# Attention with the exponential in the copy of the turned scores, sums as matrix products, and work by halves of 8 heads

### What is the reference?

```
x = x + xattn(layernorm(x), ctx, ctx, mask)          # x 2 x 1024 x 256, ctx 2 x 64 x 256
x = x + moe_ffn(layernorm(x))

xattn:  q = x wq.T, k = ctx wk.T, v = ctx wv.T, 16 heads of 16
        att = softmax(where(mask, q k.T / 4, -inf)); out = (att v) wo.T
moe_ffn: top 2 of 8 experts by softmax(x w_router.T), their two weights scaled to sum to 1
        out = sum over the two: weight * (silu(x w_gate.T) * (x w_up.T)) w_down.T   # 704 wide
```

### What was edited?

- The shifted scores are turned before the exponential; ScalarE takes the exponential in the copy out of PSUM. The separate exponential and the plain copy are gone.
- The sums over the keys are products of TensorE with a matrix of ones and zeros, 32 per group; VectorE inverts 128 x 128 values once per group and lays them out by tile; two products per group spread them over the heads' rows. VectorE's row sums, GpSimd's widening and the eight turns of the widened values are gone.
- Scores, maximum, subtraction, turning and exponential go in halves of 8 heads, with semaphores of their own.
- The orders of the loops of all engines are new: a group's last tile and its values are finished in the next group's turn, the turn of the second norm and the router one turn after that. The loops have two turns more.
- The parts of the weights are made one half (128 input rows) at a time. Squares go to a buffer of their own. Experts 0 to 5 are split in the attention loop, expert 6 in routing, expert 7 beside the expert tiles 1 to 3. The load of the down weights no longer waits for the last logits.

```diff
-            sp.wait_ge(l_ready, G)
             for e in range(E):
                 sp.dma_start(dn_raw(e), w_dn[e]).then_inc(dn_loaded[e], 16)
...
+            const(pool.memset(sum_of_pair, 1.0))
+            for b in range(2):
...
+            const(pool.memset(row_of_head, 0.0))
+            for j in range(GT):
...
+            const(pool.memset(tile_of_row, 1.0))
...
-
-            @of_group
-            def widen(g, j):
-                pool.wait_ge(rinv_ready, g * GT + j + 1)
-                if g and j == 0:
-                    pool.wait_ge(o_prod, g * KC)
-                pool.tensor_copy(rinv_w[:, j], rinv[:, j].unsqueeze(2).broadcast_to([P, H, DH]))\
-                    .then_inc(rinv_wide, 1)
...
 
-            for g in range(-3, G + 1):
-                widen(g, 0)
-                widen(g, 1)
-                scales(g - 1)
-                widen(g, 2)
-                roots_z(g - 1)
-                widen(g, 3)
-                roots_x(g + 3)
-
-
-
+            for g in range(1, G):
+                roots_x(g)
+            for g in range(G - 1):
+                roots_z(g)
+                scales(g)
...
             @of_group
-            def exps(g, j):
+            def exps(g, j, c):
                 n = g * GT + j
-                act.wait_ge(s_shifted, n + 1)
-                act.activation(s_buf[:, j % 2], s_buf[:, j % 2], ACT.Exp).then_inc(p_ready, 1)
-
-            @of_group
-            def move_pt(g, j):
-                n = g * GT + j
-                act.wait_ge(pt_prod, n + 1)
+                act.wait_ge(pt_prod, 2 * n + c + 1)
                 if g:
                     act.wait_ge(o_prod, g * KC)
-                for half in range(2):
-                    act.activation(pt[:, 4 * half:4 * half + 4, j * P:(j + 1) * P],
-                                   ps_p[:, half].rearrange("p (a n) -> p a n", a=4),
-                                   ACT.Copy).then_inc(pt_ready, 1)
+                act.activation(pt[:, 4 * c:4 * c + 4, j * P:(j + 1) * P],
+                               ps_p[:, c].rearrange("p (a n) -> p a n", a=4), ACT.Exp).then_inc(pt_ready, 1)
...
-                act.wait_ge(raw_loaded[e], 16)
-                if g:
+            squared = [0]
+            @of_group
+            def squares(g, i, half):
+                act.wait_ge(raw_loaded[2 * g + i], 16)
+                if squared[0]:
+                    act.wait_ge(wsq_ready, squared[0])
+                if g and not squared[0] % 4:
                     act.wait_ge(wsq_short, g)
-                    act.wait_ge(lo_done, 2 * g)
-                for half in range(2):
-                    act.activation(gu_half(gu_part(2 * g, i).bitcast(BF16), half), gu_half(gu_raw(e), half), ACT.Square,
-                                   accum_out=wsq[:, half, i:i + 1]).then_inc(wsq_ready, 1)
+                act.activation(sq_out, gu_half(gu_raw(2 * g + i), half), ACT.Square,
+                               accum_out=wsq[:, half, i:i + 1]).then_inc(wsq_ready, 1)
+                squared[0] += 1
 
...
+            def high(e, half):
                 act.wait_ge(scale_ready, e // 2 + 1)
                 if e:
-                    act.wait_ge(lo_done, e)
-                act.activation(gu_part(e, 0), gu_raw(e), ACT.Copy, scale=wscale[:, e:e + 1])\
-                    .then_inc(hi_done, 1)
-
-            for g in range(-2, G):
-                exps(g, 0)
-                squares(g - 1, 0)
+                    act.wait_ge(lo_done, 2 * e)
+                act.activation(gu_k(gu_part(e, 0), half), gu_k(gu_raw(e), half), ACT.Copy,
+                               scale=wscale[:, e:e + 1]).then_inc(hi_done, 1)
...
+            for g in range(-2, G + 2):
+                exps(g - 1, 3, 0)
+                exps(g - 1, 3, 1)
+                move_z(g - 2)
+                highs(g - 2, 0, 0)
+                move_lt(g - 2)
+                if g < G:
+                    squares(g - 1, 1, 0)
+                move_o(g - 1, 0)
+                exps(g, 0, 0)
+                move_o(g - 1, 1)
+                highs(g - 2, 0, 1)
                 move_x(g + 1)
-                move_o(g - 1, 1)
-                exps(g, 1)
-                move_pt(g, 0)
-                squares(g - 1, 1)
-                shorten(g - 1)
-                exps(g, 2)
-                move_pt(g, 1)
-                move_pt(g, 2)
-                exps(g, 3)
-                high(g - 1, 0)
+                exps(g, 0, 1)
+                if g < G:
+                    squares(g - 1, 1, 1)
+                    shorten(g - 1)
+                highs(g - 2, 1, 0)
+                exps(g, 1, 0)
+                exps(g, 1, 1)
+                if g < G - 1:
+                    squares(g, 0, 0)
+                    squares(g, 0, 1)
+                highs(g - 2, 1, 1)
                 move_q(g + 1)
-                if g < G - 1:
-                    norm_z(g - 1)
-                    move_pt(g, 3)
-                    move_z(g - 1)
-                    move_lt(g - 1)
-                    high(g - 1, 1)
-                    norm_x(g + 2)
-                    move_o(g, 0)
-                else:
-                    move_pt(g, 3)
-                    norm_z(g - 1)
-                    move_o(g, 0)
-                    high(g - 1, 1)
-            move_o(G - 1, 1)
-            squares(G - 1, 0)
-            squares(G - 1, 1)
+                exps(g, 2, 0)
+                norm_x(g + 2)
+                exps(g, 2, 1)
+                norm_z(g - 1)
+            for i in range(2):
+                for half in range(2):
+                    squares(G - 1, i, half)
             shorten(G - 1)
-            move_z(G - 2)
-            move_lt(G - 2)
-            norm_z(G - 1)
-            high(G - 1, 0)
-            move_z(G - 1)
-            move_lt(G - 1)
-            high(G - 1, 1)
...
+            for half in range(KC):
+                high(E - 2, half)
...
+                    high(E - 1, t - 1)
             with act.Fori(EARLY // 2, LOOPS) as r:
...
             @of_group
-            def shift(g, j):
+            def shift(g, j, c):
 
                 n = g * GT + j
-                dve.wait_ge(s_prod, n + 1)
-                ps3 = ps_s.rearrange("p b (h k) -> p (b h) k", h=HC)
-                dve.tensor_reduce(mx[:, j % 2], ps3, AX.X, ALU.max).then_inc(mx_ready, 1)
-                dve.wait_ge(mx_ready, n + 1)
+                of_half = slice(HC * c, HC * (c + 1))
+                dve.wait_ge(s_prod, 2 * n + c + 1)
+                ps3 = ps_s[:, c].rearrange("p (h k) -> p h k", h=HC)
+                dve.tensor_reduce(mx[:, j % 2, of_half], ps3, AX.X, ALU.max).then_inc(mx_ready, 1)
+                dve.wait_ge(mx_ready, 2 * n + c + 1)
                 if n >= 2:
-                    dve.wait_ge(pt_prod, n - 1)
-                dve.tensor_tensor(s_buf[:, j % 2].rearrange("p (h k) -> p h k", h=H), ps3,
-                                  mx[:, j % 2].unsqueeze(2).broadcast_to([P, H, S2]),
+                    dve.wait_ge(pt_prod, 2 * (n - 2) + c + 1)
+                dve.tensor_tensor(s_buf[:, j % 2].rearrange("p (h k) -> p h k", h=H)[:, of_half], ps3,
+                                  mx[:, j % 2, of_half].unsqueeze(2).broadcast_to([P, HC, S2]),
                                   ALU.subtract).then_inc(s_shifted, 1)
 
             @of_group
-            def sums(g, j):
-                n = g * GT + j
-                dve.wait_ge(p_ready, n + 1)
-                dve.tensor_reduce(ssum[:, j % 2], s_buf[:, j % 2].rearrange("p (h k) -> p h k", h=H),
-                                  AX.X, ALU.add).then_inc(sum_ready, 1)
-                dve.wait_ge(sum_ready, n + 1)
-                if g:
-                    dve.wait_ge(rinv_wide, n - GT + 1)
...
+            def invert(g):
+                dve.wait_ge(sum_prod, g + 1)
+                if g == 0:
+                    dve.wait_ge(const_done, CONST_C)
+                else:
+                    dve.wait_ge(spread_prod, g * KC)
+                dve.reciprocal(rinv, ps_a[:, 0, 0:P]).then_inc(rinv_short, 1)
+                dve.wait_ge(rinv_short, g + 1)
+                dve.tensor_tensor(rinv_of_tile, rinv.unsqueeze(1).broadcast_to([P, GT, P]),
+                                  tile_of_row.unsqueeze(2).broadcast_to([P, GT, P]), ALU.mult)\
+                    .then_inc(rinv_ready, 1)
...
                 dve.wait_ge(o_moved, g * KC + c + 1)
+                dve.wait_ge(spread_prod, g * KC + c + 1)
                 if g and c == 0:
...
+            for g in range(-2, G + 2):
+                shift(g, 0, 0)
+                lows(g - 3, 1, 0)
+                shift(g, 0, 1)
+                lows(g - 3, 1, 1)
+                invert(g - 1)
                 move_logits(g - 2)
-                stats_x(g + 2)
-                low(g - 2, 1)
                 divide(g - 1, 0)
-                shift(g, 1)
-                sums(g, 0)
+                shift(g, 1, 0)
                 divide(g - 1, 1)
-                shift(g, 2)
-                sums(g, 1)
```

(282 more changed lines are left out.)

8 lines of the change are left out of this document (1 added, 7 removed).

### Where does the old version spend its time?

The page is one execution under the profiler, slowest core; times in us unless marked ns, Lnnn a source line. Parts: engine busy times, 40 slices in busy tenths (PEclk is TensorE's granted clock), DMA queues, the critical chain, the costliest instruction groups (busy, mean ns, idle before and its releaser), DMA issues.

```text
span 472.2 us, 8720 instructions
## 1 busy us (share of the span) xinstructions
PE 369.9 (78%) x2335; PEld 241.2 (51%) x2335; DVE 268.4 (57%) x506; ACT 224.1 (47%) x343; POOL 192.3 (41%) x332
## 2 busy tenths in 40 slices
PE   3679985993974752168979799999999999999960
PEld 2244542562452531136546476777766666666540
DVE  4576874785693458958747444444444444444420
ACT  2346874975774566836545233333333333333310
POOL 4231333024015010584455456555555555555331
PEclk9989997898795565569999899999999999999995
DMA  9992011011010026614444557767556555656630
GB/s 297 423 425 120 0 47 44 0 46 44 0 47 23 22 89 268 267 34 85 85 67 84 76 90 107 107 97 107 97 103 107 104 104 101 106 106 102 88 54 0
DMA packets 73330, 49.25 MB, mean 104 GB/s; under 512 B 58992, under 2 KB 69488, under 8 KB 72272
## 3 DMA queue, kind: packets, MB, share of 16 engines
q1 hardware_dynamic: 65376, 38.80, 31.3%
q0 software_dynamic: 7488, 9.32, 12.5%
q10 hardware_dynamic: 432, 0.66, 0.4%
HBM read 26.31 MB, written 9.31 MB: 75 GB/s over the span
## 4 chain that ended last, share of the span: by engine, by line
PE 58%; DVE 13%; issue 8%; DMA 7%; POOL 6%; ACT 5%; ACTq 0%; POOLq 0%; DVEq 0%; SPq 0%
PE psum L1357 26%; PE psum L1193 5%; DMA region_b<-z_rows,g_cur 4%; PE psum L1372 4%; PE psum L1373 4%; PE psum L1374 4%; DVE mx L865 2%; POOL newton L378 2%; PE psum L1221 2%; PE psum L1342 2%; PE psum L1178 2%; PE psum L1240 1%; PE psum L1376 1%; DVE region_a L869 1%; PE psum L1259 1%
## 5 line engine op out<-in xcount | busy, mean ns | idle before, releaser
L1357 PE MATMUL psum<-gu,region_b 128*128 x936 | 149.3, 317 | 6.1 <-issue 2.2
L1357 PEld LDWEIGHTS psum<-gu,region_b 128*128 128x128 f16 x936 | 90.0, 99 | 58.2 <-issue 11.6
L560 POOL DMA_INDIRECT out<-xn,s_cur x39 | 62.2, 1595 | 89.3 <-DVE xn L1086 44.9
L1077 DVE SCALAR_TENSOR_TENSOR region_b<-psum,uinv_tile,region_b 128x352 f32<-128x352 f32 x78 | 45.1, 583 | 81.1 <-PE psum L1357 81.1
L794 ACT ACTIVATE region_b<-psum,inv_tile 128x352 f32<-128x352 f32 x78 | 43.1, 553 | 80.7 <-PE psum L1357 80.7
L543 POOL DMA_INDIRECT region_b<-z_rows,g_cur x39 | 44.4, 1139 | 33.9 <-POOL g_cur L540 32.9
L1193 PE MATMUL psum<-region_a 128*128 128x512 f32 x64 | 36.0, 646 | 12.2 <-ACT region_a L658 6.2
L786 ACT ACTIVATE region_b<-psum 128x256 f16<-128x256 f32 x39 | 14.9, 383 | 60.4 <-PE psum L1342 60.4
L804 ACT ACTIVATE region_b<-region_b 128x704 f16<-128x704 f32 x39 | 30.7, 787 | 9.7 <-DVE region_b L1077 9.7
L473 POOL COPY rinv_w<-rinv 128x256 f32<-128x256 f32 x16 | 6.4, 398 | 65.9 <-DVE rinv L882 65.9
L912 DVE SCALAR_TENSOR_TENSOR gu<-gu,wscale 128x2816 f16<-128x2816 f32 x8 | 25.2, 3150 | 13.2 <-ACT gu L721 13.1
(11 more groups left out here) (208 smaller groups left out, 650.0 us busy)
## 6 DMA issues: line engine op xcount, KB each, us to landing
gu<-in_w_gu SPq DMA_DIRECT2D x8, 1408.0 KB, 19.8
region_a<-in_w_dn SPq DMA_DIRECT2D x8, 768.0 KB, 9.2
region_b<-in_x SPq DMA_DIRECT2D x4, 512.0 KB, 6.9
out<-region_b SPq DMA_DIRECT2D x4, 512.0 KB, 2.9
z_rows<-z_s SPq DMA_DIRECT2D x4, 512.0 KB, 2.9
region_b<-z_rows,g_cur POOLq DMA_INDIRECT x39, 2.9
out<-xn,s_cur POOLq DMA_INDIRECT x39
z_s<-region_b SPq DMA_TRANSPOSE x20
```

Source lines behind the costliest of these rows:

```text
L560: pool.indirect_dma_start(out=out, out_offset=bass.IndirectOffsetOnAxis(ap=s_cur[:, s:s + 1], axis=0), in_=y_out[:, s], in_offset=None, bo ...
L1077: dve.scalar_tensor_tensor(hid[:, c * CW:(c + 1) * CW], pg[:, 2 + c, 0:CW], uinv_tile[:, bass.ds(t, 1)], gate[:, c * CW:(c + 1) * CW], ALU ...
L1357: last = pe.matmul(pg[:, c, 0:CW], z[:, k], gu[:, bass.ds(e, 1), part, k, c * CW:(c + 1) * CW] .rearrange("p o n -> p (o n)"), start=(k == ...
```

### What were the times without the change?

| what | us |
|---|---|
| median of 3 runs (range) | 472.37 (471.77 to 474.53) |
| profiled execution, its span | 473.93, 472.2 |

### What did the forecast say?

The prediction saw no engine full where the change acts, but one long ring of waits per group. It summed 472.4 - 17 (groups) + 2 (last expert's halves), tail about zero, to 457 us, 443 to 469 in 8 of 10 cases.

### What happened to the run time?

New time over old: 0.9358, so faster.

The kernel after takes 442.9 us, median of 4 runs (440.64 to 444.27), against 472.95 us before; the ratio is 0.9358 (95% interval 0.9309 to 0.9407).

A forecast was written before the change was run, and what follows sets the result against it.

The forecast's parts named there:

- ring of waits: In each attention group: score maximum, row sums, widening, second norm's roots, ScalarE's norm, TensorE's next turn; the change breaks it.
- the 17 us of the groups: Four group stretches of 35.1, 31.5, 37.3 and 26.7 us were to shrink by 17 us together.
- the "about zero" of the tail: Tail to first expert tile: two 2.6 us weight passes leave, but square passes cost back the earlier norm's gain: about zero.
- TensorE's need: In each group after the change: engines need 22 to 31 us, TensorE most.
- the table's four stretches: The profile's four attention group stretches before the change: 35.1, 31.5, 37.3 and 26.7 us.
- 5, 3, 6 and 3: Forecast shrinkage in us of the four group stretches, in order.
- an earlier last norm: In the tail: its gain was to be cancelled by the last four square passes, 1.38 us each.
- The passes that leave: Per group: row sums leave VectorE (4.8 us), the separate exponential leaves ScalarE (4.2 us); widening leaves GpSimd.
- TensorE's new products: Per group: 32 sum products and two spreading products replace eight turns, estimated at 2 us more.
- the two weight passes that were to leave: Passes of 2.6 us each, forecast to leave the stretch after the last logits.
- The last expert's halves: Beside the first expert tiles: 1.3 us each on ScalarE, as much on VectorE, adding about 2 us.
- The way to a slower time: TensorE waits in its new program, stretches stay as long, extra work adds some 6 us: 478 us; slower by over 1% 0.06.

### Why was the prediction too careful?

The direction and the reason were right (each group's ring of waits, from the score maximum over sums, widening and the second norm's roots to TensorE's next turn, is gone), the size was not. The prediction took 15 us off the kernel, 17 off the four groups of the attention, nothing off the tail and 2 on for the experts; it lost 30.

**Main cause.** In the attention loop and its tail, 154.7 us before and 123.8 us after, TensorE's idle time fell from 40.9 to 15.0 us; that is 26 of the 30.9 us. The other 5.0 us are TensorE's own busy time, 113.8 to 108.8 us, although it has more products to run: its granted clock was 0.86, 0.77 and 0.57 in the third and fourth group and the tail before, and 1.00, 1.00 and 0.90 after. In the two middle groups after the change TensorE has no gap left (26.30 busy of 26.38 us, 27.72 of 27.81), so its work is now the bound.

**What took the idle time away is not one part of the change.** Disturbed in the new kernel one at a time, three parts each cost more than half of the 30 us: with GpSimd's second-norm roots held until the next group's last scores were shifted it took 467.3 us (24 us back), with TensorE waiting for both halves of a tile before it went on 468.5 us (25.6 back), with VectorE's row sums put back as work whose result nothing waits for 459.0 us (16 back). They add up to 66 us, more than the whole gain: any one of them is enough to make TensorE wait again. None of the three is the old state of its part: the roots came 4 us later than in the old order, the joined waits ran in an order made for halves, and the sums stood in no chain. So the runs show that the new time hangs on each of them, not what each is worth. One part alone in the old kernel gave nothing: with the roots moved ahead of the widening and the scales it took 474.5 us against 473.3, because the wait passed from the norm to the weights' scales, to the weight pass behind them and to the copy of the queries behind that one, from 2.36 to 5.55 us at the scores of two groups.

**The step that failed: two terms of the sum, the 17 us of the groups and the "about zero" of the tail.** Between the same events of both kernels, the prediction's terms measured as follows.

| term | forecast, us | before, us | after, us | measured, us |
|---|---|---|---|---|
| first scores to the last group's value products | -17 | 130.7 | 108.0 | -22.7 |
| from there to the first expert product | about 0 | 53.6 | 46.7 | -6.9 |
| expert tiles | +2 | 268.4 | 266.5 | -1.9 |
| ahead of the first scores | 0 | 19.4 | 20.1 | +0.6 |

In the groups the mis-sized number was TensorE's need, put at its busy time before plus 2 us of new products per group. That busy time, 97.4 us in the table's four stretches, was read at granted clocks of 0.82 to 0.95; with 8 us it makes 105.4. Measured were 100.9 us, with all new products in them and the clock at 0.92 in the first group and 1.00 in the others: some 4.5 of the 5.7 us that were missing. The waits that the forecast left in place, 8.2 us in the four groups, were close: 7.1 us remained. How the 17 us were divided (5, 3, 6 and 3) can't be judged, because the table's inner cuts lay at different tiles. From first scores to first scores the groups gained 4.3, 0.6, 9.4 and 8.4 us. In the third and fourth group TensorE had stood 4.2 and 4.3 us before the turned norm, in the fourth also 3.2 us before an exponential and 6.6 us before the last widened sums.

In the tail the prediction weighed ScalarE's passes and an earlier last norm, not TensorE's own products. The tail up to the turn of the last norm went from 24.0 to 15.8 us, and all of that is TensorE's busy time, 16.40 to 7.90 us; its idle time stayed at 7.6 and 7.9. The turn of the third group's norm and its router (3.5 us in the old tail) now run ahead of the last value products, and the products left run at a higher clock: the output projection took 6.76 us before and 3.72 after.

**The passes that leave.** Listed as equal, they were not. As busy time on its engine the row sum cost 16 us when it was put back on VectorE; the exponential put back on ScalarE cost nothing: 442.8 us, beside 442.9 without it. Both were also steps of the old chain, the exponential between the subtraction and the turning, the row sum ahead of the widening and the value products. What it is worth that they left this chain no run shows, for in both runs nothing waited for their results.

**TensorE's new products** were put at 2 us more per group. In the third group the 32 sum products take 2.0 us and the spreading products 2.1; the eight turns that they replace took 1.8 before. That is 2.3 us; the term is right.

**Routing.** The squares of the last two experts stand, as forecast, ahead of the exponential, and also of TensorE's product of their sums, which waited 5.80 us for them; routing takes 1.2 us longer. ScalarE's busy time in it rose from 21.42 to 24.79 us: of the two weight passes that were to leave, the halves of one (2.8 us) still run there.

**The last expert's halves**, put at 2 us: they ran between 188.4 and 206.3 us. From the second tile's first product to the seventh's the kernel took 35.74 us before (211.67 to 247.41) and 36.30 after (181.60 to 217.90), so 0.6 us. The 1.9 us by which the whole expert part is shorter were not traced to the change; its tiles wait for gathers at different places in the two executions.

**The way to a slower time**, TensorE waiting in its new program, did not come: its longest wait within the groups is 2.3 us, and in the tail 7.1 us for the last norm. The run with the roots held shows that it was real: waits of 3.75, 6.42 and 8.75 us at the turned norm, with the lower clock behind them, took 24 of the 30 us away, and the kernel still stayed below the 473.3 us of before.

### What carries over to other kernels?

Where several chains of waits end on one engine, moving one of them may show nothing until the others are moved too: earlier roots gave 0 us in the old kernel, and later ones cost 24 us in the new. Size such a rebuild by what the bound engine needs at its full clock, in the tail as well as in the loop, cut at the same event in both kernels, and ask whether each of its waits is covered. A pass on an engine with room is free only if nothing that the bound engine waits for stands behind it in that engine's order.

### What did the runs show of the hardware?

One of GpSimd's small steps took 2.94 us where the others of its kind took 0.20, and it did so while VectorE's weight pass, which reads two tensors in SBUF, ran from 107.09 to 110.24 us (timeline of the kernel before; the same happened at 70.11 and 144.32 us):

```profile
106.25 0.20 POOL L378 TENSOR_TENSOR newton<-newton 128x4 f32<-128x4 f32 x1
...
107.09 3.15 DVE L912 SCALAR_TENSOR_TENSOR gu<-gu,wscale 128x2816 f16<-128x2816 f32 x1 [2.25 <-ACT gu L721]
107.37 2.94 POOL L378 TENSOR_TENSOR newton<-newton 128x4 f32<-128x4 f32 x1
```

With the pass in halves, in the new kernel with the roots held until the next group's last scores were shifted, two such steps took 1.53 and 1.45 us beside passes of 1.68 and 1.69 us. The Trainium skill says in "GPSIMD Engine Reference", section "Specifications", that GpSimd shares its SBUF interfaces with VectorE and contends with instructions that have two SBUF inputs; this trace agrees. The three long steps of the kernel before all lie in the second norm's roots, for which TensorE's turns then waited twice, 4.24 and 4.33 us. In the kernel before with the roots moved ahead, no GpSimd step took over 0.45 us from 60 to 151 us, and at 474.5 us it was not faster; its other waits had grown, so no run here separates what those 3 us cost.

TensorE's granted clock followed its waits. In the same run the 32 sum products took 1.96 us at 42.74 us, where nothing stood before them (granted clock 1.00, which is 2.4 GHz), and 3.57 and 3.64 us behind the waits of 3.75 and 6.42 us (granted clock 0.50 from 73.97 to 77.37 and from 110.90 to 114.32 us, which is 1.2 GHz).
